# Moving the experts of block 4 behind the last transposes, and giving the last tile's sum to VectorE

**Profile.** One profiled execution on the slowest core, in us unless ns is written; L12 is line 12 of the kernel. 1 busy time (PEld: TensorE's weight loads), 2 busy tenths in 40 slices (PEclk: granted clock), 3 DMA queues, 4 the chain that ended last, 5 costly groups with the idle time before them and its releaser, 6 DMA issues.

```text
span 2584.2 us, 45236 instructions
## 1 busy us (share of the span) xinstructions
PE 2517.2 (97%) x15057; PEld 2314.0 (90%) x15057; DVE 2118.7 (82%) x6229; ACT 1812.4 (70%) x3542; POOL 450.2 (17%) x839
## 2 busy tenths in 40 slices
PE   6999999999999999999999999999999999999997
PEld 5889998999988999889998999899998999989996
DVE  6896788878888788887788878888779887898677
ACT  4767766677667776777767767677776777667765
POOL 0000221012210131101311013010140102301135
PEclk9999999999999999999999999999999999999999
DMA  1000000000000000000000000000000000000000
GB/s 39 1 19 1 4 10 1 22 4 7 7 4 19 4 7 7 23 1 4 10 4 23 1 4 10 4 22 2 4 10 4 22 1 4 13 1 4 1 10 13
DMA packets 11317, 23.10 MB, mean 9 GB/s; under 512 B 1360, under 2 KB 7760, under 8 KB 11088
## 3 DMA queue, kind: packets, MB, share of 16 engines
q1 hardware_dynamic: 11088, 20.20, 2.2%
HBM read 10.76 MB, written 9.44 MB: 8 GB/s over the span
## 4 chain that ended last, share of the span: by engine, by line
PE 72%; DVE 18%; ACT 5%; issue 3%; POOL 1%; DMA 0%; SPq 0%; ACTq 0%; DVEq 0%; POOLq 0%
PE ps L1178 21%; PE ps L1180 20%; PE ps L1179 20%; PE ps L1198 10%; DVE row_space L977 5%; DVE pt_lo L992 4%; ACT row_space L731 1%; PE ps L1323 1%; DVE pt_lo L1072 1%; ACT row_space L783 1%; DVE t_tok L1015 1%; DVE pt_lo L1077 1%; ACT pt_hi L742 1%; DVE gn_raw L854 1%; DVE xg_lo L937 1%
## 5 line engine op out<-in xcount | busy, mean ns | idle before, releaser
L742 ACT ACTIVATE pt_hi<-ps 128x384 fp32r<-128x384 f32 x864 | 416.8, 488 | 283.6 <-PE ps L1198 282.8
L992 DVE TENSOR_TENSOR pt_lo<-ps,pt_hi 128x384 fp32r<-128x384 f32 x864 | 474.5, 553 | 118.7 <-ACT pt_hi L742 116.4
L977 DVE TENSOR_SCALAR_CACHE_REDUCE row_space<-ps,key_bias 128x512 f32<-128x512 f32 (+1 forms) x720 | 492.9, 691 | 46.7 <-PE ps L1180 46.5
L731 ACT ACTIVATE row_space<-row_space,negmax 128x512 f32<-128x512 f32 (+2 forms) x432 | 403.0, 933 | 89.1 <-DVE negmax L986 88.2
L1198 PE MATMUL ps<-ident,row_space 128*128 128x128 f32 x2736 | 444.2, 273 | 3.7 <-ACT row_space L731 3.7
L1198 PEld LDWEIGHTS ps<-ident,row_space 128*128 128x128 f32 x2736 | 346.8, 141 | 73.8 <-ACT row_space L731 5.9
L1178 PE MATMUL ps<-pt_hi,v_hi 128*128 128x384 f32 x864 | 352.7, 408 | 13.9 <-DVE pt_lo L992 6.7
L1077 DVE TENSOR_TENSOR pt_lo<-row_space,pt_hi 128x768 fp32r<-128x768 f32 x260 | 251.5, 968 | 93.7 <-ACT pt_hi L792 93.3
L783 ACT ACTIVATE row_space<-ps,shift 128x768 f32<-128x768 f32 x260 | 234.0, 900 | 132.6 <-PE ps L1180 127.9
L1178 PE MATMUL ps<-pt_hi,tn_hi 128*128 128x384 f32 x864 | 304.8, 353 | 7.2 <-DVE pt_lo L1077 5.8
L1179 PE MATMUL ps<-pt_lo,tn_hi 128*128 128x384 f32 x864 | 292.9, 339 | 0.0
(11 more groups left out here) (207 smaller groups left out, 5380.4 us busy)
## 6 DMA issues: line engine op xcount, KB each, us to landing
x_chan<-x SPq DMA_DIRECT2D x24, 384.0 KB, 4.1
y<-acc SPq DMA_DIRECT2D x48, 192.0 KB, 1.9
t_tok<-eb SPq DMA_DIRECT2D x1, 516.0 KB, 5.3
t_tok<-ew SPq DMA_DIRECT2D x1, 516.0 KB, 6.1
row_space<-wqkv SPq DMA_DIRECT2D x1, 192.0 KB, 3.4
se_sb<-se SPq DMA_DIRECT2D x1, 68.0 KB, 4.6
biases<-channel SPq DMA_DIRECT2D x1, 2.0 KB, 4.9
```

Of the source, the lines that this page charges most:

```text
L731: act.activation(part, part, ACT.Exp, bias=negmax[:, r:r + 1], accum_out=dparts[:, n, r, u:u + 1]).then_inc(p_rows_ready, 1)
L742: act.activation(pt_hi[:, slot, :], ring_bank(step)[:, 0:BW], ACT.Copy)\
L977: dve.tensor_scalar(row_part(n, r, a, w), ring_bank(step)[:, 0:w], key_bias[:, row:row + 1], None, ALU.add, ALU.max, accum_out=mx[:, row % ...
L992: dve.tensor_tensor(pt_lo[:, slot, :], ring_bank(step)[:, 0:BW], pt_hi[:, slot, :], ALU.subtract).then_inc(pt_lo_ready, 1)
```

**Starting point.**

| what | value |
| --- | --- |
| time, median of 3 runs (lowest to highest) | 2583.87 us (2582.97 to 2584.84) |
| time of the profiled execution | 2585.89 us |
| its span | 2584.2 us |
| busy share of the span: TensorE, VectorE, ScalarE, GpSimd | 97%, 82%, 70%, 17% |
| chain that ended last: TensorE, VectorE, ScalarE, GpSimd | 72%, 18%, 5%, 1% |
| store of a block (192 KB), issue to landing | 1.9 us |
| start of the last output transposes (o1t of block 5) | 2560.57 us |
| start of its router's sums on VectorE | 2570.53 us |
| end of its gates on VectorE | 2573.94 us |

**Reference program.**

```python
# --- layer 0 (conv_attn_hybrid) ---
x = x + _L0_conv_ref(_gn(x), ...)
# --- layer 1 (conv_attn_hybrid) ---
t = _to_tokens(x)
t = t + _L1_attn_ref(_ln_t(t))
t = t + _L1_ffn_ref(_ln_t(t), router_w, router_b, expert_w, expert_b)

def _L1_ffn_ref(x, router_w, router_b, expert_w, expert_b):
    router_probs = jax.nn.softmax(x @ router_w + router_b, axis=-1)
    top_p, top_i = jax.lax.top_k(router_probs, 2)
    top_p = top_p / jnp.sum(top_p, axis=-1, keepdims=True)
    expert_out = jnp.einsum('bnd,edc->bnec', x, expert_w) + expert_b      # 8 experts, 128 x 128
    gathered = jnp.take_along_axis(expert_out, top_i[..., None], axis=2)
    return jnp.einsum('bnk,bnkc->bnc', top_p, gathered)
```

**Change tried.** Only the last batch is concerned. The tiles of block 4 move from slots 53 to 55 into slots 57 to 62, behind `o1t` and `uln` of block 5 and among its `uapply`, `ut`, `router` and `gates`; the tiles of block 5 stand in slots 63 to 65. Because `ut` of block 5 now comes ahead of the last experts of block 4, block 5's normalized tokens go to `q_hi` and `q_lo`, and block 4 of the last batch has three sets of term buffers in `x_chan`. The last tile of all has its terms in `keep`, waits for no earlier tile, and its sum of five terms is made by VectorE and not by GpSimd.

```diff
@@ -139,8 +139,8 @@
 LAST_O1_SLOTS = [20, 23, 38, 40, 48, 56]
 LAST_MOE_SLOTS = [(5, 8, 11, [13, 13, 15, 16, 17, 18]), (21, 24, 25, [26, 26, 28, 29, 30, 31]), (27, 32, 33,
                   [34, 35, 36, 37, 37, 39]), (39, 41, 42, [43, 43, 44, 44, 45, 45]), (43, 46, 47,
-                  [48, 48, 49, 49, 50, 50]), (48, 51, 52, [53, 53, 54, 54, 55, 55]), (56, 59, 61,
-                  [62, 62, 63, 64, 65, 65])]
+                  [48, 48, 49, 49, 50, 50]), (48, 51, 52, [57, 57, 58, 60, 60, 62]), (56, 59, 61,
+                  [63, 63, 64, 64, 65, 65])]
 PROJECT_SLOTS = {0: [('xg', 0)], 2: [('xg', 1)], 4: [('xg', 2)], 10: [('qproj', 0), ('vproj', 0)], 12: [('vproj', 1)],
                  16: [('base', 0)], 18: [('vproj', 2)], 19: [('vproj', 3), ('qproj', 1)], 20: [('vproj', 4), ('vproj', 5)],
                  22: [('base', 1)], 35: [('base', 2)]}
@@ -296,9 +296,12 @@
            "expert": 3, "lnapply": 2, "uapply": 2}
 
 
+LAST_BLOCK, LAST_TILE = (B - 1, NB - 1), ("scaled", B - 1, NB - 1, TPB - 1)
+
+
 def linked(step):
 
-    return CHAINED.get(step[0], 0)
+    return 4 if step == LAST_TILE else CHAINED.get(step[0], 0)
 
 
 def count():
@@ -557,11 +560,13 @@
 
             return LINKS[step] + links
 
-        def term_of(m, k, i):
-
-
+        def term_of(b, m, k, i):
+
+            if ("scaled", b, m, k) == LAST_TILE:
+                return keep[:, 0, i * 128:(i + 1) * 128]
             if m == 4:
-                return x_chan[:, (k % 2 * 5 + i) * 128:(k % 2 * 5 + i + 1) * 128]
+                slot = k if b + 1 == B else k % 2
+                return x_chan[:, (slot * 5 + i) * 128:(slot * 5 + i + 1) * 128]
             return terms[:, (m + k) % 2, i, :]
 
         def residual(m, k):
@@ -569,8 +574,18 @@
             return t_tok[:, TPB * m + k, :] if m < 4 else t_late[:, TPB * (m - 4) + k, :]
 
         def tile_before(b, m, k, distance):
+            if ("scaled", b, m, k) == LAST_TILE:
+                return None
+            if (b, m) == (B - 1, 4):
+                distance = 3
             t = (b * NB + m) * TPB + k - distance
             return (t // (NB * TPB), t // TPB % NB, t % TPB) if t >= 0 else None
+
+        def u_high(b, m):
+            return q_hi[:, 0, :] if (b, m) == LAST_BLOCK else u_hi[:, :]
+
+        def u_low(b, m):
+            return q_lo[:, 0, :] if (b, m) == LAST_BLOCK else u_lo[:, :]
 
         def tiled(ap):
             return ap.rearrange("p (t w) -> p t w", w=128)
@@ -643,9 +658,9 @@
                 if kind == "ln":
                     pool.wait_ge(ln_var_ready, at(ln_var_ready, *step))
                     pool.tensor_tensor(ln_rs[:, :], ln_ve[:, :], minus_half[:, :], ALU.pow).then_inc(ln_rstd_ready, 1)
-                if kind == "scaled":
+                if kind == "scaled" and step != LAST_TILE:
                     m, k = step[2:]
-                    term = [term_of(m, k, i) for i in range(5)]
+                    term = [term_of(b, m, k, i) for i in range(5)]
                     total, paired = acc[:, m % 2, k, :], at(terms_paired, *step) * 4 - 4
                     pool.wait_ge(terms_ready, at(terms_ready, *step))
                     pool.tensor_tensor(term[0], term[0], term[1], ALU.add).then_inc(terms_paired, 1)
@@ -811,7 +826,7 @@
                                    ACT.Copy).then_inc(o1_chan_ready, 1)
                 elif kind == "ut":
                     act.wait_ge(ring_full, filled(step))
-                    act.activation(u_hi[:, :], ring_bank(step)[:, 0:BW], ACT.Identity,
+                    act.activation(u_high(b, step[2]), ring_bank(step)[:, 0:BW], ACT.Identity,
                                    bias=plus_one[:, :]).then_inc(u_hi_ready, 1)
                 elif kind == "gates":
                     act.wait_ge(logit_max_ready, at(logit_max_ready, "router", *step[1:]))
@@ -825,7 +840,7 @@
                     if earlier:
                         act.wait_ge(tile_added, at(tile_added, "scaled", *earlier))
                     for e in range(E // 2):
-                        ins = act.activation(term_of(m, k, e), ring_bank(step)[:, e * 128:(e + 1) * 128],
+                        ins = act.activation(term_of(b, m, k, e), ring_bank(step)[:, e * 128:(e + 1) * 128],
                                              ACT.Identity, scale=gates[:, m % 2, k, E // 2 + e:E // 2 + e + 1])
                     ins.then_inc(terms_ready, 1)
 
@@ -1095,8 +1110,8 @@
                     ins.then_inc(o1_added, 1)
                 elif kind == "ut":
                     dve.wait_ge(u_hi_ready, at(u_hi_ready, *step))
-                    dve.scalar_tensor_tensor(out=u_lo[:, :], in0=ring_bank(step)[:, 0:BW], scalar=1.0,
-                                             in1=u_hi[:, :], op0=ALU.add, op1=ALU.subtract).then_inc(u_lo_ready, 1)
+                    dve.scalar_tensor_tensor(out=u_low(b, step[2]), in0=ring_bank(step)[:, 0:BW], scalar=1.0,
+                                             in1=u_high(b, step[2]), op0=ALU.add, op1=ALU.subtract).then_inc(u_lo_ready, 1)
                 elif kind == "router":
                     m = step[2]
                     dve.wait_ge(ring_full, filled(step))
@@ -1149,7 +1164,7 @@
                     earlier = tile_before(b, m, k, 2)
                     if earlier:
                         dve.wait_ge(tile_added, at(tile_added, "scaled", *earlier))
-                    sums = acc[:, m % 2, k, :], term_of(m, k, 4)
+                    sums = acc[:, m % 2, k, :], term_of(b, m, k, 4)
                     for e in range(E // 2):
                         term = ring_bank(step)[:, e * 128:(e + 1) * 128]
                         gate = gates[:, m % 2, k, e:e + 1]
@@ -1164,6 +1179,19 @@
                         if e < E // 2 - 1:
                             link(ins)
                     ins.then_inc(expert_added, 1)
+                elif step == LAST_TILE:
+                    m, k = step[2:]
+                    term = [term_of(b, m, k, i) for i in range(5)]
+                    total = acc[:, m % 2, k, :]
+                    dve.wait_ge(expert_added, at(expert_added, "expert", b, m, k))
+                    link(dve.tensor_tensor(total, total, term[4], ALU.add))
+                    dve.wait_ge(terms_ready, at(terms_ready, *step))
+                    link(dve.tensor_tensor(term[0], term[0], term[1], ALU.add))
+                    link(dve.tensor_tensor(term[2], term[2], term[3], ALU.add))
+                    dve.wait_ge(vector_chain, chained(step, links[0]))
+                    link(dve.tensor_tensor(term[0], term[0], term[2], ALU.add))
+                    dve.wait_ge(vector_chain, chained(step, links[0]))
+                    dve.tensor_tensor(total, total, term[0], ALU.add).then_inc(tile_added, 1)
                 assert links[0] == linked(step), (kind, links[0])
 
             for step in PLAN:
@@ -1360,8 +1388,8 @@
                     for k in range(TPB):
                         tile = slice(k * 128, (k + 1) * 128)
                         out = ring_bank(step)[:, k * 2 * E:(k + 1) * 2 * E]
-                        pe.matmul(out, u_lo[:, tile], rw_pair[:, :, :], start=True, stop=False)
-                        ins = pe.matmul(out, u_hi[:, tile], rw_pair[:, :, :], start=False, stop=True)
+                        pe.matmul(out, u_low(b, m)[:, tile], rw_pair[:, :, :], start=True, stop=False)
+                        ins = pe.matmul(out, u_high(b, m)[:, tile], rw_pair[:, :, :], start=False, stop=True)
                     ins.then_inc(ring_full, 1)
                 elif kind in ("expert", "scaled"):
                     m, k = step[2:]
@@ -1371,7 +1399,7 @@
                     cols = slice(half * 512, (half + 1) * 512)
                     out = ring_bank(step)
 
-                    three(out, u_hi[:, tile], u_lo[:, tile], ew_hi[:, cols], ew_lo[:, cols]).then_inc(ring_full, 1)
+                    three(out, u_high(b, m)[:, tile], u_low(b, m)[:, tile], ew_hi[:, cols], ew_lo[:, cols]).then_inc(ring_full, 1)
 
             for step in PLAN:
                 take(step)
```

**Effect.** The kernel needs nearly the same time, 0.13% less.

The changed kernel took 2581.06 us (median of 22 runs, 2579.73 to 2583.55), the kernel before 2584.35 us (22 runs, 2582.97 to 2586.43). The ratio is 0.9987 with a 95% interval of 0.9981 to 0.9993: 3.3 us faster, by the interval 1.8 to 4.9 us. That is under 0.2%.

A forecast was written before the change was run, and what follows sets the result against it. The prediction took the last 30 us as a chain of dependent steps; its terms (minus 3.1, plus 0.6, minus 0.9, plus 0.4, 0.4 and 0.5, minus 2.2) were summed to about minus 4.4 us: 2579.5 us, range 2577.7 to 2581.4.

The forecast's parts named there:

- within 0.2%: Whole kernel: the outcome counted as the same time as before, chance 0.66, against 0.31 for faster and 0.03 for slower.
- Block 4's experts stand ahead of the last values: Start of block 5's addition: without block 4's experts ahead on TensorE and VectorE, it starts near 2558.65, minus 3.1 us.
- Two of the moved tiles do not quite fit into VectorE's gaps: VectorE: first tile (1.1 us) exceeds the wait for GpSimd's power (0.97), third delays router's sums about 0.4; plus 0.6 us.
- Beside GpSimd's sums the norm's application takes 1.3 us: Block 5's norm: application beside GpSimd's sums of block 4 takes 1.31 us, alone 0.86; estimated plus 0.4 us.
- TensorE's clock stays up: Block 5's transposes and router: TensorE's pause is some 3 us, so full speed makes both shorter, minus 0.9 us.
- The router's comparisons lose 0.4 us to GpSimd: Block 5's router on VectorE: comparisons run beside GpSimd's sums of block 4, plus 0.4 us.
- VectorE sums the last tile meanwhile, so GpSimd's second tile ends the chain: End of the kernel: one GpSimd tile of 2.17 us leaves the chain, minus 2.2 us.
- half a microsecond is lost again beside VectorE's sums: Last tiles of block 5: GpSimd loses time where VectorE's sums run beside it, plus 0.5 us.
- The strongest way to end slower: Clock falls in the pauses, TensorE runs block 4's experts at half speed before the router, GpSimd ends later: about 2589.5 us.

**Why the prediction was right, and which of its steps was not.**

The prediction was 2579.5 us, range 2577.7 to 2581.4, with "within 0.2%" as the likeliest outcome; measured were 2581.06 us and a ratio of 0.9987. So direction and range held, and the point stood 1.6 us too low; against the kernel before, timed beside it, -3.3 us stand for the -4.4 that were forecast. (The terms as they were printed add up to -4.3.) Moments below, where no trace time is given, are counted from the start of the last exponential of the scores on ScalarE, the last event ahead of the change.

The main cause of the measured gain is that two stretches left the chain that ends the kernel. Block 4's experts had held back block 5's addition, which now starts 2.91 us earlier. And the third of three tiles that GpSimd summed one after the other went to VectorE, so that the last part, from GpSimd's first tile of block 5 to the last sum, became 1.89 us shorter. Between the two, 1.59 us were given back. With the last tile's sum on VectorE but the slots as before, the last sum of all ended 1.8 us earlier than in the kernel before (0.2 of it by the third set of term buffers, which this run kept); with the moved slots but GpSimd summing the last tile, 1.2 us earlier; with both, 3.2 to 3.5 us in three profiles. These are readings of traces, one for each half: the medians of the two halves lay 1.0 and 0.2 us under the kernel before, neither clear of noise.

The steps of the prediction, one by one:

- **Block 4's experts stand ahead of the last values, minus 3.1 us.** Right: 2.91 us. The low parts are done 2.84 us after the exponential, the last values start 0.05 us later, and the addition waits for the transposes and for no expert.
- **Two of the moved tiles do not quite fit into VectorE's gaps, plus 0.6 us.** Of about the right size, but in another place. VectorE's first tile began late, behind 0.36 us that the profile calls issue, and the norm's application then began 0.48 us behind GpSimd's power in place of 0.03. The third tile cost nothing visible: the router's sums began 0.40 us after the start of the router's last matmul, as before.
- **Beside GpSimd's sums the norm's application takes 1.3 us, plus 0.4.** Right: 1.27 us against 0.86. When GpSimd was made to wait until the tokens were ready, it took 0.85 us. The Trainium skill, "SBUF — State Buffer", section "SBUF: two separate sides", has a mechanism for it: VectorE and GpSimd share a pair of ports, locked for a whole instruction by whichever starts first, and VectorE needs it when it runs in a mode that uses two ports, or when it reads two SBUF inputs while GpSimd reads SBUF. The trace agrees for what it can show: the expert tiles' instructions, with at most one SBUF tensor beside the one from PSUM, took 0.34 us beside GpSimd's sums as they did without them. No run here isolates the ports.
- **TensorE's clock stays up, minus 0.9 us.** This is the step that failed. The prediction counted on a pause of some 3 us, shorter than the 5.8 us before, in which the clock had fallen 4.2 us after TensorE stopped. The pause was 3.8 us, yet the granted clock fell to 0.50 (1.2 GHz of 2.4) behind it, 4.6 us after TensorE had stopped and 0.8 us after it had resumed. It fell after the transposes, which did gain their 0.35 us, and in the middle of the six matmuls of block 4's experts that stand ahead of the router: four of them started 0.43 us apart in place of 0.23, and the router started 0.8 us behind its tokens' low parts in place of 0.05. From the transposes to the router's sums it took 3.89 us (3.55 and 3.63 in two more profiles of the same kernel) where 3.65 stood before; 3.15 were forecast, the 0.9 off and 0.4 for VectorE's third tile on. That is 0.7 of the 1.1 us by which the traces miss the forecast. With four more rounds of three matmuls in the pause, which left 1.0 us of it, the clock stayed at 1.00, and the sums came 0.5 to 0.85 us earlier.
- **The router's comparisons lose 0.4 us to GpSimd.** Undersized: 0.61 us (from the router's sums to the end of the gates 4.02 against 3.41; 4.06 and 4.02 in two more profiles). With the slots left as before it was 3.42 us, with only the slots moved 4.02. The rows account for all of it: three of VectorE's operations with two SBUF inputs met GpSimd's sums of block 4 and took 0.62, 0.34 and 0.37 us in place of 0.35, 0.18 and 0.18; the others are as long as before. Only the first is a comparison, the other two are the products in the gates. This term is tied to the one on the clock: with the clock kept up it rose to 1.23 us, since more of the comparisons then met the same sums. So the missing clock explains the late router, but its repair did not bring the forecast time back: the last sum ended 24.82 us after the last exponential with it, 24.88 to 25.17 without. The prediction had added the two terms up as if they did not touch each other.
- **VectorE sums the last tile meanwhile, so GpSimd's second tile ends the chain: minus 2.2 us, of which half a microsecond is lost again beside VectorE's sums.** The loss was oversized: the last part went from 6.59 to 4.70 us, so 0.28 us of GpSimd's 2.17 for a tile were lost. "Meanwhile" held only just. GpSimd's second tile ended the chain in the first profile; in two more of the same kernel, and with the slots left as before, VectorE's sum of the last tile ended it, 0.15, 0.16 and 0.48 us behind GpSimd, since it waits for ScalarE's last terms.

The strongest way to end slower that the prediction named, at 2589.5 us, had its premises: the clock fell, and TensorE ran block 4's experts slowly ahead of the router. It cost 0.8 us at the router, and nothing like the 10 us between that time and the forecast, since only four of six matmuls ran at half speed there, and GpSimd's sums of block 4 were done before those of block 5 came up.

What stays open: why the clock fell at 12.1, 12.4 or 12.5 us in three traces of one kernel; and what the 0.36 us of issue ahead of VectorE's first tile are. Four semaphore waits stand in front of that instruction, but four stand in front of block 5's first tile too, and that one began 0.09 us behind the gates. No run took the waits away.

**What to carry to other kernels.**

At the end of a kernel, where one engine waits for the next, work that depends on nothing there belongs into the gaps of the chain and not ahead of its last steps; but each gap has to be measured on the engine that fills it, with what it does to the others: here 1.6 of 4.8 us were given back that way. A serial sum on one engine can be cut by giving its last piece to an engine that is idle by then, with a buffer of its own so that it waits for no earlier piece; here that brought 1.6 to 1.9 us, and the piece then stood so close to the end of the chain that it often was the end. And where runs differ by more than the change is worth (2579.7 to 2583.6 us here), align the traces on the last event ahead of the change, and profile the same kernel more than once before a few tenths are believed.

**What the runs showed of the hardware.**

- The granted clock fell with TensorE at work again, 4.6 us after it had stopped and 0.8 us after it had resumed, and stayed at 0.50 for 6.8 us through nearly unbroken matmuls; with a pause of 1.0 us in the same place it stayed at 1.00. The Trainium skill, "TensorE: Matmul & The Clock Gate", section "What's actually happening", names two states, 1.2 and 2.4 GHz; the traces agree (matmuls of 512 columns 0.43 us apart at 0.50, 0.23 at 1.00).
- The time from TensorE's stop to the fall was not the same from trace to trace: 4.2 us in the kernel before, 4.6, 5.1 and 5.0 us in three profiles of the changed one, and 2.8 us behind the last matmul of the run whose pause had been filled (2570.73 to 2573.5). So the length of a pause alone did not tell whether the clock would fall.
- GpSimd's additions of 128 x 128 took 0.45 us alone and mostly 0.5 to 0.6 us beside VectorE's operations of 128 to 192 columns with two SBUF inputs, and VectorE's comparisons of 192 columns in turn 0.50 to 0.68 us where they took 0.35 alone.
- VectorE's first expert tile began behind 0.36 us of idle time that the profile calls issue, 0.36 to 0.38 us in six traces of kernels with the moved slots. Its cause was not isolated.
